# A cross-attention stack whose batches run in two interleaved chains: three chains in a three-stage period

### What is the reference?

```python
def _L0_xattn_ref(target_hidden_states, hidden_states, trans_W, trans_b):
    scores = jnp.einsum('bsd,btd->bst', hidden_states, target_hidden_states)
    attn = jax.nn.softmax(scores, axis=-1)
    ti = jnp.einsum('bst,btd->bsd', attn, target_hidden_states)
    cat = jnp.concatenate([hidden_states, ti], axis=-1)
    return jnp.tanh(jnp.einsum('bsf,fd->bsd', cat, trans_W) + trans_b) + hidden_states
...
def _mha_layer(q, k, v, Wq, bq, Wk, bk, Wv, bv, gamma, beta):
    Q, K, V = relu(q @ Wq + bq), relu(k @ Wk + bk), relu(v @ Wv + bv)    # then split into H = 4 heads
...
    scores = jnp.einsum('hbqd,hbkd->hbqk', Qh, Kh) / jnp.sqrt(jnp.float32(dh))
    scores = jnp.where(key_mask == 0.0, NEG, scores)                     # key_mask: is the row's sum not zero
    attn = jax.nn.softmax(scores, axis=-1) * query_mask
    out = jnp.einsum('hbqk,hbkd->hbqd', attn, Vh) ... + q
    return _layer_norm(out, gamma, beta)
...
for i in range(3):
    enc = _mha_layer(q, k, v, ...)
    enc = leaky_relu(enc @ Wff[i] + bff[i], negative_slope=0.2) + enc
    q, k, v = enc, enc, enc
```

### What does the change do?

Three batches are under way, in 21 rounds of three and one batch alone. Time is cut in periods, one for each unit (batch and layer). In a period one unit is projected (`natural`, `queries`, `keys`, `row`, `values`), the unit before it attends (`scores` to `mix`), and the unit before that is normed and fed (`spread` to `encode`). What passes from stage to stage has three buffers; what lives within a stage (`prob`, `prob_t`, `res`, `z`, `ln_t`, `ff` and others) has one, and so has each use of the eight PSUM banks: 0 to 3 for scores and transposes, 2 and 3 also for the mix, 4 to 7 for the rest. `row` (the mask row) and `values` stand ahead of the four `turn` steps (the transposes of the probabilities), and `feed` stands between the turns and `mix`. The alignment of a coming batch is done in the three periods out of nine in which a layer 0 is fed. All of `queries` and `values` is now read out on ACT, all of the key mask product is made on POOL, and both operands of two small DVE products are tensors instead of one being a per-partition scalar.

```diff
 
...
-        ps = [ctx.enter_context(nc.psum_tensor(f"ps_{c}", [P, 4, 512], F32)) for c in "ab"]
...
+        align_rsum = sb("align_rsum", [P, ST])
+        align_e = sb("align_e", [P, ST, T_CTX])
+        align_p = sb("align_p", [P, ST, T_CTX])
+        align_pt = sb("align_pt", [P, S])
...
+
+        keep_bf = sb("keep_bf", [P, ST], BF16)
+        keep_row = sb("keep_row", [P, S])
+        any_keep = sb("any_keep", [P, 1])
...
+        prob = sb("prob", [P, ST, HEADS, S])
+        prob_t = sb("prob_t", [P, HEADS, ST, S])
...
+        var = sb("var", [P, ST])
...
+        ln_hi = sb("ln_hi", [P, DT, S], F32R)
+        ln_lo = sb("ln_lo", [P, DT, S], F32R)
...
+        ps = ctx.enter_context(nc.psum_tensor("ps", [P, 8, 512], F32))
...
+        BANK_MIX = 2
+        BANK_NATURAL, BANK_ROW, BANK_AL_X = 4, 4, 4
+        BANK_Q, BANK_V = 5, 5
+        BANK_K, BANK_AL_SCORES = 6, 6
+        BANK_ZT, BANK_FF = 7, 7
...
-                return dict(scores_b=["align_x"], values_b=["align_out"], turn_b=["align_encode"]), A, 0, it
-
-            def attention(c, l, it, *between):
-                def others(name):
-                    for places, c2, l2, it2 in between:
-                        for other in places.get(name, []):
-                            do(other, c2, it2, l2)
-
-                for name in ["natural", "queries", "keys", "values_a", "scores_a", "scores_rest", "scores_b", "values_b",
-                             "turn_a", "turn_b", "mix"]:
-                    do(name, c, it, l)
...
-
-            def chain_round(it, it_before, last):
-
-                coming = [] if last else [it + 1]
-                before = [] if it_before is None else [it_before]
-                attention(A, 0, it, *[tail(B, 2, i) for i in before], align_b(it), *[split(A, i) for i in coming])
-                attention(B, 0, it, *[align_a_attention(i) for i in coming], tail(A, 0, it))
-                attention(A, 1, it, tail(B, 0, it))
-                attention(B, 1, it, tail(A, 1, it))
...
+            def period(it, l, c):
+                def at(back):
+                    k = l * CHAINS + c - back
+                    return unit(it + k // PER_ROUND if k < 0 or k >= PER_ROUND else it, k % PER_ROUND // CHAINS, k % CHAINS)
+
+                project, attend, feed, coming, aligned = at(0), at(1), at(2), at(-1), at(2)
+                if coming is not None and coming.l > 0:
+                    coming = None
...
+                step("scores_0", attend)
+                step("maxes_0", attend)
+                step("scores_1", attend)
+                step("spread", feed)
+                step("exps_0", attend)
+                step("maxes_1", attend)
+                step("natural", project)
+                step("center", feed)
+                step("exps_1", attend)
+                step("queries", project)
+                step("keys", project)
+                step("encode_first", coming)
+                step("norm", feed)
+                step("row", project)
+                step("values", project)
+                step("turn_0", attend)
+                step("turn_1", attend)
+                step("turn_2", attend)
+                step("turn_3", attend)
+                step("norm_parts", feed)
+                step("align_scores", aligned)
+                step("align_probs", aligned)
+                step("feed", feed)
+                step("align_turn", aligned)
+                step("leak", feed)
+                step("encode", feed)
+                step("mix", attend)
+                step("align_out", aligned)
+
+            def rounds(it):
+                for l in range(LAYERS):
+                    for c in range(CHAINS):
+                        period(it, l, c)
...
+            def natural(u):
+
...
+            def queries(u):
+                if u.l == 0:
+                    pe.wait_ge(x0lo_rd, u.b * DT + DT)
+                else:
+                    pe.wait_ge(enclo_rd, encoded(u) * DT)
+
+                pe.wait_ge(v_rd, u.n)
+                for m in range(DT):
+                    mm = project(bank2(BANK_Q), u.l, 0, m, enc_hi[u.c], enc_lo[u.c])
+                mm.then_inc(q_mm, 1)
...
+            def row(u):
+
+                pe.wait_ge(nat_rd, u.n + 1)
+                if u.l == 0:
+                    pe.wait_ge(ckeep_rd, u.b * 2 + 2)
                 else:
...
+            def values(u):
+
+                pe.wait_ge(q_rd, u.n + 1)
+                a_hi, a_lo = (ct_hi, ct_lo) if u.l == 0 else (enc_hi, enc_lo)
+                for b, (t, n) in enumerate(key_blocks(u.l)):
+                    out = bank2(BANK_V)[0:n, b, :]
+                    for k in range(DT):
+                        three(out, a_hi[u.c][:, k, t:t + n], a_lo[u.c][:, k, t:t + n], w_hi[:, u.l, 2, k, :], w_lo[:, u.l, 2, k, :],
+                              k == 0, False)
+                    mm = pe.matmul(out, ones_r[:, 0:n], bv_split[:, u.l, :], start=False, stop=True)
+                mm.then_inc(v_mm, 1)
+
...
+            def scores_0(u):
+                pe.wait_ge(q_rd, u.n + 1)
+                pe.wait_ge(kt_rd, u.n * DT + DT)
+                scores(u, 0)
+
+            def scores_1(u):
+
+                pe.wait_ge(att_rd, u.n * ST)
+                scores(u, 1)
+
+            def turn(u, j):
+                pe.wait_ge(p_rd, u.n * (2 * HEADS) + (HEADS + j + 1))
+                for b, (t, n) in enumerate(key_blocks(u.l)):
+                    for s in range(ST):
+                        mm = pe.transpose(bank2(j)[0:n, b, s * P:(s + 1) * P], prob[:, s, j, t:t + n], ident[:])
+                mm.then_inc(pt_mm, 1)
+
...
+            def mix(u):
+                pe.wait_ge(v_rd, u.n + 1)
+                pe.wait_ge(vcol_rd, u.n + 1)
+                blocks = key_blocks(u.l)
                 for s in range(ST):
...
+                    for j in range(HEADS):
                         h = HEAD_OF_SLOT[j]
                         if s == 0:
...
+                            pe.wait_ge((ptd_rd, pta_rd)[j % 2], u.n * 2 + (j // 2 + 1))
+                        if s == 0 and j == 0:
+
+                            pe.wait_ge(ptd_rd, u.n * 2 + 2)
                         for b, (t, n) in enumerate(blocks):
...
+                            mm = pe.matmul(ps[:, BANK_MIX + s, h * VH:(h + 1) * VH], prob_t[0:n, j, b, s * P:(s + 1) * P],
+                                           v[u.c][0:n, b, h, :], start=b == 0, stop=b == len(blocks) - 1)
+                    mm.then_inc(av_mm, 1)
+
...
+            def feed(u):
+                pe.wait_ge(lnlo_rd, u.n * DT + DT)
+                for m in range(DT):
+                    mm = project(bank2(BANK_FF), u.l, 3, m, ln_hi, ln_lo)
+                mm.then_inc(ff_mm, 1)
...
+            def natural(u):
+                act.wait_ge(nat_mm, u.n + 1)
                 for s in range(ST):
...
+            def row(u):
+                n = T_CTX if u.l == 0 else S
+                act.wait_ge(row_mm, u.n + 1)
+                act.wait_ge(none_rd, u.n)
+                act.activation(keep_row[:, 0:n], ps[:, BANK_ROW, 0:n], ACT.Copy, accum_out=any_keep[:]).then_inc(row_rd, 1)
+
+            def values(u):
+                act.wait_ge(keepv_rd, u.n + 1)
+                act.wait_ge(v_mm, u.n + 1)
+                for b, (t, n) in enumerate(key_blocks(u.l)):
+                    ins = act.activation(v[u.c][0:n, b, :, 0:DH], bank2(BANK_V)[0:n, b, :].rearrange("p (h d) -> p h d", h=HEADS),
+                                         ACT.Relu, scale=keep_v[0:n, b:b + 1])
+                ins.then_inc(v_rd, 1)
...
+            def turn(u, j):
+                n, nb = (T_CTX, 1) if u.l == 0 else (P, ST)
+                act.wait_ge(pt_mm, u.n * HEADS + (j + 1))
+                act.wait_ge(av_mm, u.n * ST)
+                act.activation(prob_t[0:n, j, 0:nb, :], bank2(j)[0:n, 0:nb, :], ACT.Copy).then_inc(pta_rd, 1)
+
...
+            def row(u):
+                n = T_CTX if u.l == 0 else S
+                pool.wait_ge(kraw_rd, u.n * DT + DT)
+                pool.wait_ge(row_rd, u.n + 1)
+                for m in range(DT):
+                    pool.tensor_tensor(kt[u.c][:, m, 0:n], kt_raw[:, m, 0:n], keep_row[:, 0:n], ALU.mult).then_inc(kt_rd, 1)
+
...
+            def row(u):
+                n, nb = (T_CTX, 1) if u.l == 0 else (P, ST)
+                kept = ctx_keep[u.c][0:n, 0:1] if u.l == 0 else keep_q[u.c][0:n, 0:nb]
+                dve.wait_ge(row_rd, u.n + 1)
+                dve.tensor_scalar(none_keep[:], any_keep[:], 0.0, None, ALU.is_equal).then_inc(none_rd, 1)
+                dve.wait_ge(none_rd, u.n + 1)
+                dve.tensor_tensor(keep_v[0:n, 0:nb], kept, none_keep[0:n, 0:1].broadcast_to([n, nb]), ALU.max).then_inc(keepv_rd, 1)
+                dve.wait_ge(keepv_rd, u.n + 1)
+                dve.tensor_copy(v[u.c][0:n, 0:nb, :, DH], keep_v[0:n, 0:nb].unsqueeze(2).broadcast_to([n, nb, HEADS])).then_inc(vcol_rd, 1)
+
+            def maxes(u, s):
+                n = T_CTX if u.l == 0 else S
```

(221 more changed lines are left out.)

739 lines of the change are left out of this document (270 added, 469 removed).

### What did one profiled run look like?

The page is one execution under the profiler, slowest core; times in us unless marked ns, Lnnn a source line. Parts: engine busy times, 40 slices in busy tenths (PEclk is TensorE's granted clock), DMA queues, the critical chain, the costliest instruction groups (busy, mean ns, idle before and its releaser), DMA issues.

```text
span 3280.7 us, 68107 instructions
## 1 busy us (share of the span) xinstructions
PE 3038.3 (93%) x23552; PEld 2717.8 (83%) x23552; DVE 2435.2 (74%) x7899; ACT 1886.8 (58%) x5569; POOL 1017.7 (31%) x1284
## 2 busy tenths in 40 slices
PE   5999999999999999999999999999999999999998
PEld 4888888888888888888888888888888888888887
DVE  5777777777777777777777777777777777777777
ACT  3556555555555555555555556555565555555554
POOL 1323333233332333332333223333322333233322
PEclk9999999999999999999999999999999999999999
DMA  2000000000000000000000000000000000000000
GB/s 70 14 9 14 17 17 17 9 9 17 17 17 9 9 17 17 17 12 9 14 17 17 17 9 9 17 17 17 10 10 14 17 17 12 9 14 17 17 7 7
DMA packets 62291, 49.26 MB, mean 15 GB/s; under 512 B 20450, under 2 KB 62114, under 8 KB 62116
## 3 DMA queue, kind: packets, MB, share of 16 engines
q1 hardware_dynamic: 62116, 47.69, 4.8%
HBM read 30.89 MB, written 16.78 MB: 15 GB/s over the span
## 4 chain that ended last, share of the span: by engine, by line
PE 48%; issue 18%; ACT 12%; DVE 11%; POOL 10%; DMA 0%; POOLq 0%; SPq 0%; DVEq 0%; ACTq 0%
PE ps_a L501 7%; PE ps_b L338 4%; PE ps_a L338 4%; PE ps_b L340 4%; PE ps_b L339 4%; PE ps_b L501 4%; PE ps_a L481 3%; PE ps_a L340 3%; PE ps_a L339 3%; POOL enc_lo_a L668 2%; PE ps_a L510 2%; ACT ln_t_a L620 2%; PE ps_b L454 2%; PE ps_b L481 2%; PE ps_b L510 2%
## 5 line engine op out<-in xcount | busy, mean ns | idle before, releaser
L501 PE MATMUL ps_b<-v_b,prob_t_b 128*128 128x65 f32 (+1 forms) x2560 | 315.9, 276 | 5.3 <-DVE prob_t_b L809 0.9
L501 PEld LDWEIGHTS ps_b<-v_b,prob_t_b 128*128 128x128 f32 (+1 forms) x2560 | 302.0, 192 | 19.3 <-DVE prob_t_b L809 13.9
L501 PE MATMUL ps_a<-v_a,prob_t_a 128*128 128x65 f32 (+1 forms) x2560 | 309.9, 276 | 0.0
L597 ACT ACTIVATE prob_a<-ps_a,nmax_a 128x256 f32<-128x256 f32 (+1 forms) x768 | 265.7, 429 | 68.7 <-DVE nmax_a L787 68.7
L501 PEld LDWEIGHTS ps_a<-v_a,prob_t_a 128*128 128x128 f32 (+1 forms) x2560 | 299.3, 192 | 7.2 <-issue 0.2
L597 ACT ACTIVATE prob_b<-ps_b,nmax_b 128x256 f32<-128x256 f32 (+1 forms) x768 | 262.5, 430 | 47.6 <-DVE nmax_b L787 47.6
L675 POOL TENSOR_TENSOR enc_t_a<-ff_a,ln_t_a 128x256 f32<-128x256 f32 x128 | 97.6, 780 | 517.8 <-DVE ff_a L891 517.8
L675 POOL TENSOR_TENSOR enc_t_b<-ff_b,ln_t_b 128x256 f32<-128x256 f32 x128 | 95.6, 765 | 494.1 <-DVE ff_b L891 494.1
L454 PE MATMUL ps_a<-kt_a,qt_a 64*128 64x256 f32 (+1 forms) x1536 | 215.1, 363 | 29.8 <-DVE kt_a L773 29.5
L787 DVE TENSOR_REDUCE nmax_a<-ps_a 128x2 f32<-128x512 f32 (+1 forms) x384 | 206.8, 559 | 35.7 <-PE ps_a L454 35.7
L787 DVE TENSOR_REDUCE nmax_b<-ps_b 128x2 f32<-128x512 f32 (+1 forms) x384 | 204.3, 560 | 35.7 <-PE ps_b L454 35.7
(11 more groups left out here) (232 smaller groups left out, 9559.8 us busy)
## 6 DMA issues: line engine op xcount, KB each, us to landing
xt_a<-in_x_t SPq DMA_DIRECT2D x32, 256.0 KB
xt_b<-in_x_t SPq DMA_DIRECT2D x32, 256.0 KB
out_t<-final_a SPq DMA_DIRECT2D x32, 256.0 KB, 2.2
out_t<-final_b SPq DMA_DIRECT2D x32, 256.0 KB, 2.2
stage_w<-in_w_qkvf SPq DMA_DIRECT2D x6, 512.0 KB, 4.2
ct_a<-in_ctx_t SPq DMA_DIRECT2D x32, 77.0 KB
cn_a<-in_ctx_n SPq DMA_DIRECT2D x32, 77.0 KB
ct_b<-in_ctx_t SPq DMA_DIRECT2D x32, 77.0 KB
```

Of the source, the lines that this page charges most:

```text
L501: mm = pe.matmul(ps[c][:, BANK_MIX + s, h * VH:(h + 1) * VH], prob_t[c][0:n, j, b, s * P:(s + 1) * P], v[c][0:n, b, h, :], start=b == 0, s ...
L597: act.activation(prob[c][:, s, j, 0:n], bank2(c, 2 * s + j // 2)[:, j % 2, 0:n], ACT.Exp, bias=nmax[c][:, s, j:j + 1]).then_inc(p_rd[c], 1)
```

### How fast was the old version?

| what | before |
|---|---|
| median of 3 runs | 3280.29 us (3279.1 to 3291.09) |
| span of the profiled execution | 3280.7 us |
| instructions in it | 68107 |
| PE busy from 100 to 1500 us | 1313.40 of 1400 us |
| granted PE clock in that stretch | 0.98 of full speed |
| chain that ended last | PE 48%; issue 18%; ACT 12%; DVE 11%; POOL 10% |
| HBM traffic | 15 GB/s mean |

### Faster or slower?

Run time went up by 13.6%.

The changed kernel takes 3716.62 us (median of 5 runs, 3715.32 to 3752.82) against 3279.1 us before in the same comparison: 1.1356 times as long, with a 95% interval from 1.131 to 1.1403. It is slower by some 440 us. The page is of the slowest of the five, 3752.82 us.

The account below looks back on a forecast made before the run. PE bounds the kernel before; after the change a serial loop through DVE, ACT and PE does: 17.2 us plus 1.2, 18.4 x 192 = 3533 us, plus 70 for the ends. Predicted 3600 us, range 3350 to 3800.

Parts of the forecast that it names:

- the order of the steps, not the amount of work: Whole kernel: no work removed, a new fixed order with one buffer per stage closes a serial loop; slower by over 0.5%, chance 0.80.
- The place of the stall: On PE, ahead of the feed: PE was to stall there in every period.
- The sum of the chain: Mix to next mix through DVE, ACT and PE: 17.2 us, plus 1.2 for handovers and alignment, 18.4 us a period.
- ACT's leg: On ACT, up to and including the mask row: eight exponentials (2.8 us) and nine copies (4.6 us) without a gap, 7.4 us.
- DVE's leg: On DVE: the mix's tail, value mask, two turn copies and norm parts, twelve short operations at 0.3 us each; 5.3 us.
- PE's leg: On PE: the feed (1.43 us) and only after it the mix (3.1 us on average), 4.5 us.
- The ends: Start and end of the run: filling, draining and the last batch alone, nothing overlapping, add an estimated 70 us.
- The other side: DVE and ACT run ahead, PE alone sets 15.8 us periods, plus 100 us filling: about 3140 us; faster by over 0.5%: 0.17.

### Why the prediction of slower was right, and what it missed

**The main cause.** The new order puts four operations of VectorE (DVE), the split of the normed rows into high and low parts, behind the mask row and the copies of the turned probabilities, and puts the feed that needs them ahead of the mix on TensorE (PE). So split (1.2 us) and feed (1.5 us) became links of a chain from one mix to the next that runs through ScalarE (ACT), DVE and PE in series, and PE stood idle at the feed in each of 192 periods, 332.5 us in all. With that split alone moved ahead of the mask row the kernel took 3300.72 us: 416 of the 441 us gone, and the idle time at the feed down to 75.4 us. The feed then ran on PE beside the value mask and the copies on DVE, and the mix started 3.50 us after the start of the turns in place of 5.57.

**That the order of the steps, not the amount of work, would set the time:** right. The matmuls are the same 23552, ACT was busy 1906.7 us (1886.8 before), DVE 2241.2 us (2435.2 before). No engine was full: PE was busy for 86% of the span.

**The place of the stall, ahead of the feed in every period:** right. Every feed waited, 192 of 192, 1.73 us on average and up to 2.8, and the mix behind it was then never short of data (2.3 us in all).

**The sum of the chain, 17.2 us and 1.2 for handovers and alignment, 18.4 us a period:** nearly right; the steady part of the profiled execution ran at 3651 / 192 = 19.0 us. The path is the one that was named, but errors of about 1 us in two of its legs cancelled, and that is luck.
- ACT's leg, eight exponentials and nine copies without a gap, was put at 7.4 us. It had no gap, but from the first exponential (start 1510.01) to the end of the mask row's sum (1516.50) it was 6.5 us. The nine copies had been taken at the 0.51 us of the norm's before, and most are shorter: the two of the queries took 0.71 us together (1513.59 to 1514.30).
- DVE's leg, the end of the mix with the first maximum, then value mask, turn copies and split, was put at 5.3 us from means over the layers. In a period of layers 1 or 2 it was 2.5 us (from the last reciprocal at 1525.60 to ACT's first exponential at 1528.12) and 3.75 us (from the mask row to the end of the split, 1516.53 to 1520.28), 6.3 us in all. Two tiny operations that write the value mask had been counted at 0.3 us each and took 0.60 and 0.67, because GpSimd (POOL) multiplied at the same moment. With POOL's product held back until they were done, they took 0.16 and 0.18, and the kernel took 3568.04 us in place of 3716.62. The trace before could have warned: the value mask, there in another operation, already took 0.58 us on average in chain A (busy us, mean ns | idle before).

```profile
L778 DVE TENSOR_SCALAR keep_v_a<-keep_k_a,none_keep_a 128x2 f32<-128x2 f32 (+1 forms) x96 | 55.3, 577 | 3.4
```

- PE's leg, the feed and the mix, was taken at full clock: 1.43 us and, on average over the layers, 3.1. At full clock that is about what they take (1.55 for the feed; 3.68 for the mix in layers 1 and 2 and 1.91 in layer 0, 3.1 on average). No term stood for what idle time does to the clock.

**The term that was missing, the clock:** the time came out 117 us above the forecast of 3600. The granted clock fell from 0.977 to 0.884 of full speed in the profiled execution, and where it was at 1.2 GHz a mix took 6.9 us in place of 3.7, inside the chain. With matmuls that do nothing useful put into the gap ahead of the feed, the clock was 0.961 and the kernel took 3586.04 us: the lower clock had cost at least about 131 us. That is about the size of the miss, though only because the other errors nearly cancelled. The clock is not the main cause, since at 0.961 the kernel still needed 9.4% more than before.

**The ends, an estimated 70 us for filling, draining and the last batch alone:** some 30 us too low. The profiled span is 100 us longer than its matmuls need at the rate of the steady part (3751 - 3651); before, that difference was 50 us. The variant with the split moved shows the same: in its steady part it issues 10341 matmuls in 1400 us, more than the kernel before with 10206, and what it still loses to it (0.73%, from 0.56 to 0.9%) lies at the ends.

**The other side, PE alone setting the period at about 3140 us:** would have needed DVE and ACT to be ahead of the chain. They could not: DVE stood idle for 537 us at the mask row, until ACT had worked through its leg, and the split was listed behind the row although it needs nothing of it. Even with the split moved the kernel is at 3300.72 us, not at 3140.

**The place of mask row and value projection ahead of the turns,** another feature of the new order, decided nothing: with both put back behind the turns the kernel took 3709.97 us, and PE waited 333.5 us at the feed as before.

The savings of the three runs (416, 131 and 149 us) overlap and can't be added: the clock rose also in the run with the split moved (0.958) and in that with POOL held back (0.928), where PE's gaps were shorter.

### What carries over to other kernels?

When work is reordered on engines that keep their program order, busy time says little. Follow one dependency from a step to the same step of the next period, through each engine's queue, and add up what stands in front of it in every queue: that sum is a floor for the period; here 18.4 us were added up and 19.0 measured. Then compare each engine's list with the order in which the next engine needs the results. Here PE needed the split first, for the feed, and the value mask and copies only afterwards, for the mix, but DVE made them the other way round; exchanging them took 416 us of 3717 away. Where the sum makes PE idle in every period, put a price on the clock as well.

### What did the runs show of the hardware?

PE stood idle ahead of the feed once in each period of some 19 us, in 123 of 192 periods for 2.06 to 2.8 us, and the granted clock over the span was 0.884. The clock did not fall after each of these gaps: not after the one of 2.11 us ahead of the feed at 1520.33 us of the span (1.00 of full speed until 1525.5), but after the one of 2.10 us ahead of that at 1538.43, during the feed (0.50 from 1539.5 to 1547.2). With matmuls put into the gaps it was 0.961. What decides after which gap it falls is not shown.

A DVE operation with two inputs, of 128x2 elements, took 0.60 us beside a POOL product of 128x256, and 0.16 us without it; a copy of 128x8 took 0.66 and 0.18 us. The times fit a full block and not a sharing. POOL's two products run from 1516.57 to 1517.99; the first DVE operation starts at 1516.72 and ends at 1517.32, about where the first product must end (half of 1.42 us after 1516.57 is 1517.28), and the second one ends at 1518.03, with the end of the second product. With the split moved it is the same: the DVE operation on 128x2 ends at 1509.22 of that run, POOL's second product at 1509.21, and the copy behind it takes 0.18 us. The Trainium skill's page "SBUF — State Buffer", section "Who interferes with whom", says that a VectorE instruction with two SBUF inputs, or a copy in a two-port mode, contends with GpSimd for one pair of ports, and that the later one waits for the whole instruction of the other; this trace agrees for the operation with two inputs, with 0.60 against 0.16 us. In which mode the copy ran no run here shows.
